# A Mamba block with routed experts: new order in the token tiles, later block loads, identity products at the start, a new tail

**Profile.** One profiled execution on the slowest core, in us unless ns is written; L12 is line 12 of the kernel. 1 busy time (PEld: TensorE's weight loads), 2 busy tenths in 40 slices (PEclk: granted clock), 3 DMA queues, 4 the chain that ended last, 5 costly groups with the idle time before them and its releaser, 6 DMA issues.

```text
span 603.6 us, 11633 instructions
## 1 busy us (share of the span) xinstructions
PE 532.4 (88%) x3064; PEld 448.6 (74%) x3064; DVE 433.9 (72%) x1101; ACT 372.8 (62%) x960; POOL 327.5 (54%) x368
## 2 busy tenths in 40 slices
PE   2878898798998989989695989899999989999793
PEld 2556585685876858768384889799999989999682
DVE  3778689979889898998966467635343457878575
ACT  3595857646577465773531477677777857767552
POOL 2122102447556475564537747777777756666730
PEclk9989899799898998989987999999999989999897
DMA  7991303224222242211349765988576599993987
GB/s 180 301 294 59 127 38 109 95 84 149 78 110 94 95 148 80 109 70 50 113 125 392 254 214 187 306 258 265 183 221 199 171 328 288 307 283 129 335 294 249
DMA packets 70182, 111.21 MB, mean 184 GB/s; under 512 B 12676, under 2 KB 52997, under 8 KB 69608
## 3 DMA queue, kind: packets, MB, share of 16 engines
q1 hardware_dynamic: 53352, 71.11, 37.9%
q0 software_dynamic: 13056, 35.68, 15.9%
q10 hardware_dynamic: 3712, 3.67, 1.7%
HBM read 61.77 MB, written 50.74 MB: 186 GB/s over the span
## 4 chain that ended last, share of the span: by engine, by line
PE 37%; DVE 20%; issue 15%; POOL 8%; DMA 7%; ACT 6%; SPq 4%; POOLq 1%; ACTq 0%; DVEq 0%
POOL y_buf L658 8%; PE psum L727 7%; PE psum L666 5%; PE psum L667 5%; PE psum L668 5%; DVE xc L1324 2%; DVE sp L1346 2%; PE psum L702 2%; PE psum L903 2%; PE psum L802 2%; PE psum L904 2%; PE psum L905 2%; DMA tiles_in<-x_buf 2%; PE psum L885 2%; SPq L521 2%
## 5 line engine op out<-in xcount | busy, mean ns | idle before, releaser
L616 POOL DMA_INDIRECT x_buf<-row,row_id x128 | 128.1, 1001 | 58.4 <-issue 34.4
L658 POOL DMA_INDIRECT y_buf<-y_out,y_ids x96 | 96.4, 1004 | 48.9 <-issue 27.4
L608 POOL TENSOR_TENSOR m<-xc,zs 128x512 f32<-128x512 f32 x32 | 40.5, 1285 | 121.0 <-DVE shift L1386 68.8
L1677 DVE TENSOR_TENSOR t_lo<-psum,t_hi 128x512 fp32r<-128x512 f32 x72 | 48.8, 686 | 55.3 <-ACT t_hi L1176 55.2
L903 PE MATMUL psum<-ew_gu_hi,t_hi 128*128 x288 | 85.5, 297 | 1.8 <-DVE t_lo L1677 0.7
L904 PE MATMUL psum<-ew_gu_lo,t_hi 128*128 x288 | 82.4, 286 | 0.0
L905 PE MATMUL psum<-ew_gu_hi,t_lo 128*128 x288 | 82.1, 285 | 0.0
L1324 DVE SCALAR_TENSOR_TENSOR xc<-psum,cw_taps,xc 128x511 f32<-128x511 f32 (+2 forms) x96 | 71.7, 747 | 7.6 <-ACT halo_x L1028 5.3
L666 PE MATMUL psum<-x_hi,win_hi 128*128 128x512 f32 x128 | 55.6, 435 | 12.4 <-DVE win_lo L1644 10.9
L903 PEld LDWEIGHTS psum<-ew_gu_hi,t_hi 128*128 128x128 f32 x288 | 55.6, 193 | 6.0 <-issue 5.1
L1026 ACT ACTIVATE xc<-psum,cbias,cw_taps 128x512 f32<-128x512 f32 x32 | 24.9, 777 | 53.5 <-PE psum L668 52.2
(11 more groups left out here) (235 smaller groups left out, 1366.1 us busy)
## 6 DMA issues: line engine op xcount, KB each, us to landing
tiles_in<-x_buf SPq DMA_DIRECT2D x144, 144.0 KB
y_in<-y_buf SPq DMA_DIRECT2D x32, 512.0 KB, 5.4
xT<-in_x_T SPq DMA_DIRECT2D x8, 512.0 KB, 4.0
xtok<-in_x_tok SPq DMA_DIRECT2D x8, 512.0 KB, 3.6
gu_hi_buf<-w_hi_now SPq DMA_DIRECT2D x8, 512.0 KB, 2.6
out_dram<-res ACTq DMA_DIRECT2D x6, 512.0 KB, 7.2
x_buf<-pad_row SPq DMA_DIRECT2D x17, 144.0 KB
raw_gu<-in_wg_T SPq DMA_DIRECT2D x16, 128.0 KB, 3.1
```

The lines of the kernel that those rows point to most:

```text
L616: nc.gpsimd.indirect_dma_start(out=x_buf, out_offset=bass.IndirectOffsetOnAxis(ap=row_id[t % ROWS][:, b, k:k + 1], axis=0), in_=row[t % RO ...
L658: nc.gpsimd.indirect_dma_start(out=y_buf, out_offset=bass.IndirectOffsetOnAxis(ap=y_ids[:, q % IDS, i:i + 1], axis=0), in_=y_sent[:, i, :] ...
L1677: V.tensor_tensor(t_lo[par][:, k, :], x_turned(q, k), f32(t_hi[par][:, k, :]), ALU.subtract) \
```

**Starting point.**

- median of 3 runs: 602.09 us (599.31 to 604.91)
- profiled execution, its time / its span: 605.29 us / 603.6 us, granted clock 0.954
- busy: TensorE, VectorE, ScalarE, GpSimd: 532.4 (88%), 433.9 (72%), 372.8 (62%), 327.5 (54%) us
- token tiles: about 30 to 310 us
- last tile's stretch and first quads: about 300 to 345 us
- quads: about 345 to 580 us
- idle before the turning product L885, all quads: 5.6 us, 2.3 us of it for the load of tiles
- chain that ended last: TensorE 37%, VectorE 20%, issue 15%, GpSimd 8%, DMA 7%, ScalarE 6%

**Computes.**

```python
# x: (2, 2048, 256); D_INNER 512, 16 experts of width 128, 4 chosen per token, shared expert of width 256
xz = x @ W_in.T;  xs, z = split(xz)
xc = silu(causal_conv4(xs) + conv_b)
a  = softplus((xc @ W_x.T)[..., :32] @ W_dt.T + b_dt)
x  = layernorm(x + ((xc * a * silu(z)) @ W_out.T + x))
scores = sigmoid(x @ gate_w.T)              # 2 of 4 groups, then top 4 of (scores + gate_bias)
w  = 2.5 * scores[top4] / sum(scores[top4])
y  = sum over top4 of w_e * ((silu(x @ Wg_e.T) * (x @ Wu_e.T)) @ Wd_e.T)
y += (silu(x @ Ws_g.T) * (x @ Ws_u.T)) @ Ws_d.T
out = layernorm(x + (x + y))
```

**Change tried.** On TensorE, in a tile, `z_proj(t + 1, 0)` and `shared_up(t - 1, 0)` go ahead of `ranks(t - 2, t)`, and `out_proj(t)` ahead of `z_proj(t + 1, 1)`. In ScalarE's tile the gate's exponential goes behind the second softplus half, and a SiLU of z behind two of xc. In VectorE's tile `place` goes behind the second softplus half. The first table is computed in tile 6 and no longer at the head of the last tile. Identity products into bank 7, which nothing reads, run before the first projections (14), before the first step-size product (7) and before the first tile (6). The blocks beside the quads begin one quad later (LAG 5). At the end the last block is summed on VectorE, the statistics of the third norm are mixed with the pair sums, and four of the stores are issued later, three of them after the last blocks have been loaded.

```diff
--- before.py
+++ after.py
@@ -223,7 +223,7 @@
             y_evac y_id_done y_sent0_0 y_sent1_0 y_sent2_0 y_sent3_0 y_sent0_1 y_sent1_1 y_sent4_1 y_sent5_1
             y_in0 y_in1 y_in2 y_in3 y_in4 y_in5 y_in6 y_in7 y_in8 y_in9 y_in10 y_in11 y_in12 y_in13 y_in14 y_in15
             y_in16 y_in17 y_in18 y_in19 y_paired y_total
-            y_used0 y_used1 y_used2 y_used3 y_paired_dve y_summed
+            y_used0 y_used1 y_used2 y_used3 y_paired_dve y_summed last_step
             o_bn o_agg o_norm o_ready o_done o_done_dve stored""".split()
         s = {n: sem(n) for n in names}
 
@@ -279,7 +279,7 @@
             for q in range(NQ):
                 iteration(0, q)
 
-        LAG = 4
+        LAG = 5
 
         def block_beside(q):
 
@@ -290,12 +290,13 @@
         LATE_BLOCKS = range(SUB * HG, SUB * 2 * HG)
         MOST_BLOCKS, LAST_BLOCKS = LATE_BLOCKS[:SUB * (HG - 1)], LATE_BLOCKS[SUB * (HG - 1):]
         DIRECT = MOST_BLOCKS[0:2]
+        ON_DVE = LAST_BLOCKS[-1]
         PAIRED = [*MOST_BLOCKS[2:], *LAST_BLOCKS]
 
         NORMS = ((0, BESIDE), (SUB * HG, SUB * (HG + 2)), (SUB * (HG + 2), SUB * 2 * HG))
         assert max(b - a for a, b in NORMS) <= NORMED
         ACT_NORMED = SUB * (2 * HG - 1)
-        STORED_AT = {3: ((0, 4),), 7: ((4, 8),), 19: ((8, 12), (12, 16), (16, 20)), 23: ((20, 24),),
+        STORED_AT = {3: ((0, 4),), 7: ((4, 8),), 11: ((8, 12),), 23: ((12, 16), (16, 20), (20, 24)),
                      25: ((24, 26),), 27: ((26, 28),)}
         STORES = sum(map(len, STORED_AT.values())) + 2
 
@@ -361,7 +362,7 @@
             if q >= DEEP + 2:
                 return psum[:, 5, :]
             return psum[:, 2 if k == 0 else 1 if q == 0 else 5, :]
-        TABLE_TILE = HT + 1
+        TABLE_TILE = HT + 2
         GU_FREE, D_FREE = (5, 13), 8
         LATE_GATE, LATE_RANKS, LATE_SENDS, LATE_TABLE = 0, 3, 3, 6
         DEEP = 5
@@ -373,6 +374,7 @@
 
             return c % 2
         DT_BANK = 2
+        SPARE_BANK = 7
 
         def dt_bank(t, c):
 
@@ -823,14 +825,17 @@
                 if first:
                     z_proj(t + 1, 0)
                 dt_out(t, range(2, KI))
+                if not first:
+                    z_proj(t + 1, 0)
+                    shared_up(t - 1, 0)
                 if t > 1:
                     ranks(t - 2, t)
+                x_proj(t + 1, 2)
+                if first:
+                    z_proj(t + 1, 1)
+                out_proj(t)
                 if not first:
-                    shared_up(t - 1, 0)
-                    z_proj(t + 1, 0)
-                x_proj(t + 1, 2)
-                z_proj(t + 1, 1)
-                out_proj(t)
+                    z_proj(t + 1, 1)
                 x_proj(t + 1, 3)
                 if not first:
                     shared_up(t - 1, 1)
@@ -842,6 +847,14 @@
                     shared_down(t - 1, range(0, 2))
                 gate(t)
 
+            def spin(n):
+
+                for _ in range(n):
+                    pe.matmul(psum[:, SPARE_BANK, 0:P], ident[:, :], ident[:, :], start=True, stop=True)
+
+            pe.wait_ge(s["id_ready"], 1)
+            at_least(pe, "x_hi_done", 1)
+            spin(14)
             pe.wait_ge(s["win_h"], 1)
             pe.wait_ge(s["win_l"], 1)
             for c in range(2):
@@ -853,12 +866,13 @@
             for c in range(2, KI):
                 x_proj(0, c)
                 z_proj(0, c)
+            spin(7)
             pe.wait_ge(s["w_x_in"], 48)
             dt_in(0)
+            spin(6)
             pe.wait_ge(s["wdt_h"], 1)
             pe.wait_ge(s["wdt_l"], 1)
             pe.wait_ge(s["dt_ones"], 1)
-            pe.wait_ge(s["id_ready"], 1)
             tile(0, first=True)
             pe.wait_ge(s["tri_ready"], 1)
             pe.wait_ge(s["ones_ready"], 1)
@@ -968,11 +982,11 @@
 
             t = NT - 1
             dt_out(t, range(KI))
+            table_mm(0)
             shared_down(t - 2, range(2, SUB))
             gate_turn(t - 1)
+            shared_up(t - 1, 0)
             ranks(t - 2, t)
-            shared_up(t - 1, 0)
-            table_mm(0)
             out_proj_by_pairs(t)
             at_least(pe, "table_done", 2)
             turn_x(0, 0)
@@ -989,7 +1003,7 @@
             down(0, NQ - 1, tile_experts(NQ - 1))
 
 
-            for b in LATE_BLOCKS:
+            for b in LATE_BLOCKS[:-1]:
                 u = late_slot(b)
                 terms = TOP
                 if b in DIRECT:
@@ -1108,19 +1122,19 @@
                 conv_in(t + 1, range(0, 1))
                 if first:
                     shared_weights_high()
-                if not first:
-                    gate_exp(t - 1)
                 conv_in(t + 1, range(1, 2))
                 abs_part(t, range(2, KI))
                 log_part(t, range(2, KI))
+                if not first:
+                    gate_exp(t - 1)
                 if t < 2:
                     weights_high(PIECES_OF[t][0])
                 silu_z(t + 1, range(0, 1))
                 if not first:
                     shared_silu(t - 1, 0)
                 conv_in(t + 1, range(2, 3))
+                silu_xc(t + 1, range(0, 2))
                 silu_z(t + 1, range(1, 2))
-                silu_xc(t + 1, range(0, 2))
                 conv_in(t + 1, range(3, KI))
                 for i in PIECES_OF[t][1:2] if t < 2 else PIECES_OF[t]:
                     weights_high(i)
@@ -1222,6 +1236,9 @@
                     A(res[:, b, :], sum_of(g, i) if g >= HG else res[:, b, :], ACT.Identity,
                       bias=o_shift[k % 2][:, b - first:b - first + 1],
                       scale=o_rstd[k % 2][:, b - first:b - first + 1]).then_inc(s["o_done"], 1)
+                    if b == NORMS[1][1] - 1:
+                        for late in LAST_BLOCKS:
+                            at_least(act, f"y_in{late_slot(late)}", 16)
                     for a, z in STORED_AT.get(b, ()):
                         store(a, z)
 
@@ -1591,9 +1608,9 @@
                 if first:
                     dve.wait_ge(s["wsgu_h"], 1)
                     V.tensor_tensor(wsgu_lo[:, :, :], wsgu_f, f32(wsgu_hi[:, :, :]), ALU.subtract).then_inc(s["wsgu_l"], 1)
+                softplus(t, 1)
                 if t > 1:
                     place(t - 2)
-                softplus(t, 1)
                 conv(t + 1, 1)
                 conv_halo(t + 1, 0)
                 if t < 2:
@@ -1602,7 +1619,9 @@
                     shared_act(t - 1, 0)
                 conv(t + 1, 2)
                 norm_in(t, range(0, 1))
-                if t > 2:
+                if t == TABLE_TILE:
+                    first_table()
+                elif t > 2:
                     for i in PIECES_OF[t - 1]:
                         weights_low(i)
                 norm_in(t, range(1, 2))
@@ -1625,6 +1644,9 @@
                     choose(t - 1)
                 if t < 2:
                     weights_low(PIECES_OF[t][3])
+                if t == TABLE_TILE:
+                    for i in PIECES_OF[t - 1]:
+                        weights_low(i)
 
 
             V.memset(keep[:, :], 1.0).then_inc(s["keep_one"], 1)
@@ -1768,11 +1790,10 @@
                         turned_low(j, u + 2, 1)
 
             t = NT - 1
-            first_table()
-            softplus(t, 0)
+            table_out(0)
             residual(t - 2)
             gate_logits(t - 1)
-            table_out(0)
+            softplus(t, 0)
             softplus(t, 1)
             place(t - 2)
             route(t - 1)
@@ -1801,7 +1822,7 @@
 
             def total_stats(b, first):
 
-                at_least(dve, "y_total", b - SUB * HG + 2 - b % 2)
+                at_least(dve, "y_total", min(b - SUB * HG + 2 - b % 2, len(LATE_BLOCKS) - 1))
                 V.bn_stats(o_stats[:, b - first, :], sum_of(b // SUB, b % SUB)).then_inc(s["o_bn"], 1)
 
             at_least(dve, "o_ready", 1)
@@ -1813,17 +1834,30 @@
             for b in range(first + n - 2, end):
                 total_stats(b, first)
             norm(1)
-            for b in LAST_BLOCKS:
+            first = NORMS[2][0]
+            at_least(dve, "o_ready", 2)
+            for n, b in enumerate(LAST_BLOCKS):
                 pair(b)
-            at_least(dve, "o_ready", 2)
-            for b in range(*NORMS[2]):
-                total_stats(b, NORMS[2][0])
+                if n < 2:
+                    total_stats(first + 2 * n, first)
+                    total_stats(first + 2 * n + 1, first)
+            u = late_slot(ON_DVE)
+            total_stats(LAST_BLOCKS[0], first)
+            at_least(dve, "y_paired", len(PAIRED))
+            V.tensor_tensor(y_in[u][:, 0, :], y_in[u][:, 0, :], y_in[u][:, 1, :], ALU.add).then_inc(s["last_step"], 1)
+            total_stats(LAST_BLOCKS[1], first)
+            dve.wait_ge(s["last_step"], 1)
+            V.tensor_tensor(res[:, ON_DVE, :], res[:, ON_DVE, :], y_in[u][:, 0, :], ALU.add).then_inc(s["last_step"], 1)
+            total_stats(LAST_BLOCKS[2], first)
+            dve.wait_ge(s["last_step"], 2)
```

(4 more changed lines are left out.)

**Effect.** Run time went down by 2.7%.

The changed kernel takes 585.96 us (median of 4 runs, 584.51 to 586.67), against 601.79 us for the kernel before beside it. The ratio is 0.9731, 95% interval 0.9681 to 0.9782, some 16 us faster. The profiled executions have spans of 584.9 and 603.6 us, 18.7 us apart, and mean granted clocks of 0.972 and 0.954. Their distance is larger than that of the medians, since the one of the kernel before (605.29 us by its time) was longer than any of its four timed runs.

What follows compares the result with a forecast made beforehand. The prediction took a loop between TensorE and VectorE, both near full, to bound the token tiles. Its terms, 9 (tiles) + 2 (last tile) + 1 (start) + 2 (end) = 14 us, gave 588 us, range 579 to 598.

Steps and rivals of the forecast that it cites:

- the tile term: Token tiles: filling TensorE's 14.9 us of rank-product waits gains 1.5 us in each of six tiles, 9 us, limited by VectorE.
- the end term: Kernel end: half of 2.74 us of statistics move into the last load's wait, stores no longer share its time: 2 us.
- the step of the forecast that named it: Token tiles: one projection and half the shared expert ahead of the rank product should fill most of its 14.9 us wait.
- the output projection's earlier place: Token tiles: output projection ahead of another projection, so the layer norm's input is ready sooner; no size of its own.
- Last tile, 2 us forecast: Last tile: ten dependent short steps of the first table leave its head for tile 6, 2 us net.
- Start, 1 us forecast: Start: identity products bring ten early products near the later pace, 1.4 us, of which about 1 us reaches the end.
- Later block loads, counted as nothing: Block loads beside the quads: may relieve the tile loads or crowd the last quads; counted as nothing.
- The way to the other side: Held stores and block loads crowd the end, 3 us each; VectorE keeps tile pace: 608 us; slower by over 1%: 0.04.

**Why the prediction was right, and where its terms were off.**

The kernel came out at 585.96 us, 0.9731 of the time before (0.9681 to 0.9782). Forecast were 588 us, in a range of 579 to 598, from four terms: 9 us in the token tiles, 2 in the last tile, 1 at the start, 2 at the end. So the time is within the range, but the tile term was too small and the end term brought nothing that could be measured.

**The main cause.** TensorE stood at the rank product in six of the eight token tiles until VectorE had summed the gate logits (14.9 us: 1.8 to 1.95 in each of five tiles, 5.8 in the last), with a projection and half of the shared expert, which need no gate sum, queued behind. The change runs them first. With the rank product alone put back ahead of them the kernel took 596.35 us, 9.5 us more than the changed one, and four of the five full tile periods (from one output projection to the next) were 37.5 to 37.6 us again, as before, where the changed kernel has 34.9 to 35.5. The new order in the tiles alone, with nothing else of the change, gave 590.96 us, 12.0 us less than before. So the new order inside the tiles, and in it first the rank product behind the work that needs no gate sum, is the main cause of the measured outcome, and the step of the forecast that named it held. What single moves lose when they are put back does not add up to the gain, since each leaves the others waiting.

The Trainium skill, "TensorE: Matmul & The Clock Gate", section "Step-by-step: what each phase is for", says of TensorE that "The MATMULs themselves stay in program order" while only weight loads are pulled ahead. The trace agrees: no product passed the waiting one in the 1.79 us.

**The tile term was mis-sized: 9 us forecast, 15.0 measured in the five periods from the second output projection to the seventh.** The forecast took 1.5 us for each of six tiles, since VectorE at 35.76 of 40 us seemed to leave no more. Only five of the six waits lie in these periods, 9.1 us together. The sixth, 5.8 us, lies in the last tile, which had a term of its own, and the new tile order alone left it as it was. So by its own rate the term was 7.5 us for the five, and two things were missing in it. First, VectorE's limit was not reached at 1.5 us: it idled 4.24 of 40 us before and 2.22 after the change, so there was more room in it than the forecast allowed. Second, the order also cost clock. Before, some 1.7 us after the end of the 1.79 us wait, products of 512 columns start 0.43 us apart for three microseconds, at a granted clock of 0.50, the lower of TensorE's two levels (1.2 GHz), and 0.23 us apart otherwise, at 2.4 GHz. A period had a granted clock of 0.95. After it is 1.00. In the period from 197.0 to 234.6 us TensorE was busy 35.76 us and idle 1.79. In the same period after the change it is busy 34.87 and idle 0.60 of 35.47. So of 2.1 us gained, 0.9 are busy time, which no count of waits shows. With the rank product put back, clock (0.95) and busy time (35.72 us) went back with it. In the first of the five periods, 5.4 us shorter, the clock rose from 0.92 to 1.00. How its gain divides was not tried.

The Trainium skill, "TensorE: Matmul & The Clock Gate", section "Wait — 56ns, not 53.3ns?", has starts 426.7 ns apart at 1.2 GHz and 215.7 ns at 2.4 GHz for 512 columns. The trace agrees with the first and is a little slower on the second, 0.23 us.

**That the output projection's earlier place makes the layer norm's input ready sooner is seen, but not what it is worth.** VectorE's waits for the output projection fell from 9.7 to 1.3 us. With that place alone put back the kernel took 589.98 us, 3.2 us more, with intervals that overlap, and its five periods 184.4 us, 6.6 more, at an unchanged clock. But TensorE got a new wait there, 1.49 us in each period and 7.4 in all, ahead of the projection that was put back, which in the program has to wait for VectorE's use of the ranks (`place`), now later. That wait is enough for the loss. The forecast gave the step no size of its own.

**The forecast did not speak of VectorE's new order, and it is a condition of the gain.** With the ranks' use (`place`) alone put back ahead of the second softplus the kernel took 595.98 us, 9.2 us more: VectorE waits 0.9 us for the later ranks, and TensorE's output projection 2.35 us in each of five tiles for the softplus product behind them.

**Last tile, 2 us forecast.** Moving the first table's ten dependent steps, and the first softplus, from ahead of the gate sum shortened TensorE's wait in the last tile from 5.8 to 2.1 us. With the last tile's lists and the table put back the kernel took 588.81 us, 2.2 us above the changed one, within the intervals, and 3.9 us above a kernel with only the old tail on the same chip. The mechanism was right and the size, if anything, somewhat low: the forecast counted the table's steps (2.1 us, from 295.9 to 297.9 us before), and not that half of the softplus, 2.5 us behind them, moves behind the gate sum too.

**Start, 1 us forecast.** Between the traces the first output projection comes 1.5 us earlier. Before, the first eleven products are followed by the next start after 0.43 to 0.56 us. After the change they start 0.23 us apart at once, and from the first projection to the first product of the step size's second stage (line 718) it takes 18.3 us, not 20.4, so TensorE gained 2.1 us up to there, where the forecast had 1.4. A part was lost again at a wait for VectorE's convolution, 2.6 us, where it was 1.0. The identity products also have a price that the forecast left out. In the two traces with the old start the first projection stands 0.1 us behind the end of the low part of its weights (`win_lo`; 9.37 behind 9.27 us, 10.91 behind 10.81). In the six with the new start it is never ahead of 10.26 us, since the identity products run until then, and it stands 0.1 to 2.2 us behind the weights. In the changed kernel that cost 0.3 us (10.81 behind 10.52), but in the trace with only the old tail 2.2 us:

```profile
5.79 5.63 PE L853 MATMUL psum<-ident 128*128 128x128 f32 x28 [5.79 <-ACT x_hi L1031]
11.18 0.48 PE L668 MATMUL psum<-x_hi,win_hi 128*128 128x512 f32 x1
```
```profile
7.72 1.23 DVE L1663 TENSOR_TENSOR win_lo<-sp,win_hi 128x1024 fp32r<-128x1024 f32 x1 [0.82 <-ACT win_hi L1160]
```

From the end of that low part to the first output projection it is 33.7 and 33.5 us in the two traces with the old start. With the new start it is 32.5 and 31.7 us where the low part ended at 10.5 us, and 32.3 to 33.6 us in the four where it ended at 8.95 to 9.33. So by the traces the new start gives 1 to 2 us when the weights come late and less or nothing when they come early. The identity products were not run alone, so their worth is read from traces, not shown by a run.

**End, 2 us forecast: this step failed.** It said that half of 2.74 us of statistics move into the wait for the last load and that the stores no longer share that load's time, 2 us together. With the old tail the kernel took 584.87 us, ratio 0.9714 (0.9684 to 0.9743), no slower than the changed one. Both parts are there in the traces, but small. Four statistics did leave, 1.4 us, but two additions of 0.32 us came in for the last block, and from the last pair sum to ScalarE's last norms it is 5.6 us, not 6.2. The last load took 7.05, 7.34 and 7.31 us in the three traces with the stores at their old places and 6.23 to 7.00 us in the five with the stores held back, 0.6 us less in the mean. Together some 0.9 us were gained from the issue of that load to the end. It is not the sum of the two, since in three of the five traces TensorE's sums for the blocks ended the wait of the next statistic, and not the load. What the forecast did not have is the scatter ahead of it: it took 3.24 to 4.51 us with the old tail and 4.33 to 4.93 with the new one. From its issue to the end no gain is left (23.9 to 25.4 us against 24.2 to 25.0). Why it takes longer is open. In the changed kernel the store of blocks 8 to 11, which the change made earlier, is on its way beside it, from 559.56 to 564.84 us, while the scatter runs from 560.12 to 565.01. No run moved that store alone.

**Later block loads, counted as nothing.** The quads take 225.9 us against 226.5. The two traces with the old place of the loads have 226.5 and 226.8 us, the six with the later one 224.5 to 226.5. No run undid this part alone, so a small gain is possible and not shown.

**The way to the other side did not come.** It had the held stores and the later block loads crowd the end and VectorE, filled by the table, keep the tiles' pace, for 608 us. From the last gate-up products to the end it is 46.2 us, against 45.4 before. The table is computed from 263.7 to 266.0 us, behind the five faster periods, and the stretch that holds it, to the first expert product, is still 2.7 us shorter than before.

That the total was near is in part luck: the tiles gave 6 us more than forecast, and the end 2 us less. By the sum of the stretches of the two traces, the tiles are 15.0 of 18.7 us, and by the runs the tile order is 12.0 of some 16.

**What to carry to other kernels.**

Where an engine stands at a product that needs a late result, look at what is queued behind it and needs nothing of that result: run that first, and on the engine that uses the product's outcome put the use behind whatever the first engine needs next, or the wait only moves. Before such a wait on TensorE is priced by its length alone, look whether the products behind it start at a slower pace, and count that too. A single move put back can open a wait that neither kernel has; look for it before the loss is put down to the move. Identity products ahead of a load's end must be few enough to be done when it lands: here they held the first product by up to 2.2 us. Moving statistics or additions into a last load's wait is worth only what leaves the chain less what is put in, 0.7 us here, and a store taken out of one transfer's time may fall into another's, so the whole end is to be compared.

**What the hardware showed that was not expected.**

The clock does not follow from the length of a wait. In the kernel before a wait of 1.79 us in a tile was followed by three microseconds at half the pace and a granted clock of 0.95 in the period. With only VectorE's use of the ranks put back ahead of the second softplus, TensorE waited 2.35 us ahead of the output projection of each of five tiles, at 116.0, 153.0, 190.1, 227.2 and 266.0 us. Four of its five periods were granted 1.00, with 34.6 to 35.0 us busy. Only one, with 36.27 us busy, was granted 0.96:

```profile
227.24:265.97 38.73, 36.27 (x153) 27.24 (x153) 33.33 (x92) 23.60 (x43) 23.16 (x27) 0.96 0.26 89
```

What tells the two waits apart was not tried. In the kernel before, the wait stands right behind the step-size product and right ahead of the small rank products. Not every wait on TensorE is followed by the lower clock, then, and the 0.9 us of busy time above are shown for the order with the rank product ahead, not for any wait of that length.
